# One attention stage split over two passes: scatter, its eviction and the output projection one pass later

### What does this kernel compute?

```python
logits = sigmoid(xw @ Wr)                      # xw: windows of 256 normalised tokens
topk_I = first token and the 63 best others    # per window and head (6 heads)
Xg     = xw[topk_I]                            # gather
Q, K, V = split(Xg @ Wqkv)
attn   = softmax(Q @ K.T / 4) @ V
attn   = attn * topk_vals
pre    = attn @ Wo
scat   = zeros.at[topk_I].add(pre)             # scatter back to the 256 tokens
x      = x + scat @ projW.T + projb
x      = x + qlinear(relu(qlinear(layernorm(x), W1, b1)), W2, b2)
```

### Which lines change?

Stage B ends after the attention output has been split. A new stage S, one pass later, does the scatter, the eviction and the output projection of that unit. On PE the scatter stands behind the transposes of the first layer's input and ahead of the second layer, and the projection behind the second half of the bilinear product. On ACT the eviction of the scatter stands behind that of prt. The stages D, C and E come one pass later than before, and the pipeline has one pass more at its end.

```diff
 # schedule (all stages of the main loop; head and tail likewise)
-                    slot(g * GU + k, "LNPQRABDCE")
+                    slot(g * GU + k, "LNPQRABSDCE")
...
-            slot(UNITS + LEAD + 3, "E")
+            slot(UNITS + LEAD + 4, "E")
 # scalar
-                u, b, c, e = z - LEAD, z - LEAD - 1, z - LEAD - 3, z - LEAD - 4
+                u, b, y, c, e = z - LEAD, z - LEAD - 1, z - LEAD - 2, z - LEAD - 4, z - LEAD - 5
...
                     evac(prt[:].rearrange("p i q -> p (i q)"), bank[3][:, 0:384], prt_evac)
+                if "S" in on:
+                    act.wait_ge(at_done, y + 1)
+                    evac(ats[0:C, :], bank[4][0:C, :], at_evac)
                 if "C" in on:
                     act.wait_ge(xt2_done, c + 1)
...
                     hidden(2)
-                if "B" in on:
-                    act.wait_ge(at_done, b + 1)
-                    evac(ats[0:C, :], bank[4][0:C, :], at_evac)
 # vector
-                u, b, d, c = (z - LEAD - k for k in range(4))
+                u, b, d, c = (z - LEAD - k for k in (0, 1, 3, 4))
 # tensor
                     last.then_inc(xt2_done, 1)
+                if "S" in on:
+                    pe.wait_ge(att_split, y + 1)
+                    pe.wait_ge(selt_ready, y + 1)
+                    prior(pe, x2_done, y)
+                    for m in range(M6):
+                        dst = bank[4][32 * (m % 3):32 * (m % 3) + 32, m // 3 * TOK:(m // 3 + 1) * TOK]
+                        for n, part in enumerate((att_h, att_l)):
+                            last = T.matmul(dst, part[:, m].rearrange("p a d -> p (a d)"), selt[:, m, :],
+                                            start=n == 0, stop=n == 1)
+                    last.then_inc(at_done, 1)
                 if "E" in on:
...
                 if "A" in on:
                     bilinear(u, 1)
+                if "S" in on:
+                    pe.wait_ge(at_evac, y + 1)
+                    for t in range(4):
+                        last = T.matmul(bank[4][:, t * C:(t + 1) * C], ats[:, t * 128:(t + 1) * 128], wop[:],
+                                        start=True, stop=True)
+                    last.then_inc(y1_done, 1)
...
                     first_layer(c, 2)
-                if "B" in on:
-                    pe.wait_ge(att_split, b + 1)
-                    pe.wait_ge(selt_ready, b + 1)
-                    prior(pe, x2_done, b)
-                    for m in range(M6):
...
-                    last.then_inc(at_done, 1)
...
                     last.then_inc(post_done, 1)
-                if "B" in on:
-                    pe.wait_ge(at_evac, b + 1)
-                    for t in range(4):
...
-                    last.then_inc(y1_done, 1)
```

More of the change, by code:

```diff
@@ L231, in schedule @@
             slot(3 * GU + 1, "LNPQRAB", q=2)
[L232 to L235, removed]
-            with eng.Fori(4, GROUPS - 1) as g:
[L237 to L241, removed]
-                for k in range(5, GU):
-                    slot(g * GU + k, "LNPQRABDCE")
@@ L244, in schedule @@
[L244 to L261, removed]
@@ L262, in schedule @@
-            slot(UNITS + LEAD, "BDCE")
-            slot(UNITS + LEAD + 1, "DCE")
-            slot(UNITS + LEAD + 2, "CE")
-            slot(UNITS + LEAD + 3, "E")
+            slot(3 * GU + 2, "LNPQRABS", i=2, r=1)
+            slot(3 * GU + 3, "LNPQRABSD", a=2, f=1)
+            slot(3 * GU + 4, "LNPQRABSDC", p=1)
+            slot(3 * GU + 5, "LNPQRABSDCE")
+            run(3 * GU + 6, 4 * GU, "LNPQRABSDCE")
+            with eng.Fori(4, GROUPS - 1) as g:
+                slot(g * GU, "LNPQRABSDCE", s=g - 1)
+                slot(g * GU + 1, "LNPQRABSDCE", q=g - 1)
+                slot(g * GU + 2, "LNPQRABSDCE", i=g - 1, r=g - 2)
+                slot(g * GU + 3, "LNPQRABSDCE", a=g - 1, f=g - 2)
+                slot(g * GU + 4, "LNPQRABSDCE", p=g - 2)
+                for k in range(5, GU):
+                    slot(g * GU + k, "LNPQRABSDCE")
@@ new lines, in schedule @@
+            slot(UNITS - GU, "NPQRABSDCE", s=GROUPS - 2)
+            slot(UNITS - GU + 1, "NPQRABSDCE", q=GROUPS - 2)
+            slot(UNITS - GU + 2, "NPQRABSDCE", i=GROUPS - 2, r=GROUPS - 3)
+            slot(UNITS - GU + 3, "NPQRABSDCE", a=GROUPS - 2, f=GROUPS - 3)
+            slot(UNITS - GU + 4, "NPQRABSDCE", p=GROUPS - 3)
+            run(UNITS - GU + 5, UNITS - 1, "NPQRABSDCE")
+            slot(UNITS - 1, "NQRABSDCE")
+            slot(UNITS, "NRABSDCE", s=GROUPS - 1)
+            slot(UNITS + 1, "NRABSDCE", q=GROUPS - 1)
@@ new lines, in schedule @@
+            slot(UNITS + 2, "NRABSDCE", i=GROUPS - 1, r=GROUPS - 2)
+            slot(UNITS + 3, "NRABSDCE", a=GROUPS - 1, f=GROUPS - 2)
+            slot(UNITS + 4, "NRABSDCE", p=GROUPS - 2)
+            run(UNITS + 5, UNITS + GU + 2, "NRABSDCE")
+            slot(UNITS + GU + 2, "NRABSDCE", r=GROUPS - 1)
+            slot(UNITS + GU + 3, "NABSDCE", f=GROUPS - 1)
+            slot(UNITS + GU + 4, "NABSDCE", p=GROUPS - 1)
+            run(UNITS + GU + 5, UNITS + LEAD - 1, "NABSDCE")
+            slot(UNITS + LEAD - 1, "ABSDCE")
@@ L267, in metaformer_layer @@
+            slot(UNITS + LEAD, "BSDCE")
+            slot(UNITS + LEAD + 1, "SDCE")
+            slot(UNITS + LEAD + 2, "DCE")
+            slot(UNITS + LEAD + 3, "CE")
+            slot(UNITS + LEAD + 4, "E")
         block = ctx.enter_context(nc.Block())
@@ L326, in slot @@
                     stage(u + 1)
-                    if "C" in on:
+                    if "D" in on:
                         sp.wait_ge(selt_ready, u - 2)
@@ L332, in slot @@
                 if "E" in on:
-                    prior(sp, stored, 32 * (u - 4))
+                    prior(sp, stored, 32 * (u - 5))
                     apart(sp)
-                    sp.wait_ge(out_done, u - 3)
+                    sp.wait_ge(out_done, u - 4)
                     apart(sp)
                     for w in range(2):
-                        sp.dma_start(window_of(out_v, u - 4, w), part_of(u - 4, w)).then_inc(stored, 16)
+                        sp.dma_start(window_of(out_v, u - 5, w), part_of(u - 5, w)).then_inc(stored, 16)
                 if "L" in on:
@@ L401, in slot @@
                     attach_sigmoids(a)
-                e, d, n = z - LEAD - 4, z - LEAD - 2, z + 1
+                e, d, n = z - LEAD - 5, z - LEAD - 3, z + 1
                 norm = "P" in on or "D" in on
@@ L914, in slot @@
                     last.then_inc(post_done, 1)
-                if "B" in on:
-                    pe.wait_ge(at_evac, b + 1)
-                    for t in range(4):
-                        last = T.matmul(bank[4][:, t * C:(t + 1) * C], ats[:, t * 128:(t + 1) * 128], wop[:],
-                                        start=True, stop=True)
-                    last.then_inc(y1_done, 1)
                 if "Q" in on:
```

### What did one profiled run look like?

How to read it: one execution, slowest core, us unless ns; L and a number is a source line. 1 busy time by engine, 2 the same in 40 slices (tenths; PEclk the granted TensorE clock), 3 DMA queues, 4 the chain that set the end, 5 groups by cost and what they waited for, 6 DMA issues and landing times.

```text
span 7011.3 us, 233100 instructions
## 1 busy us (share of the span) xinstructions
PE 5745.2 (82%) x60782; PEld 4483.9 (64%) x60782; DVE 6422.4 (92%) x21679; ACT 5290.5 (75%) x14314; POOL 4909.3 (70%) x7537
## 2 busy tenths in 40 slices
PE   5888888888888888888888888888888888888887
PEld 3666666666666666666666666666666666666666
DVE  4999999999999999999999999999999999999987
ACT  3777777777777777777777777777777777777777
POOL 7767766777777777767677777677776777776754
PEclk9999999999999999999999999999999999999998
DMA  2222222222222222222222222222222322222221
GB/s 63 87 87 85 88 86 83 88 85 88 86 85 86 87 87 87 87 85 85 87 88 86 87 86 85 87 87 86 86 86 84 88 85 88 86 85 86 87 74 61
DMA packets 520252, 594.32 MB, mean 85 GB/s; under 512 B 69072, under 2 KB 445104, under 8 KB 518864
## 3 DMA queue, kind: packets, MB, share of 16 engines
q1 hardware_dynamic: 518864, 577.85, 27.4%
HBM read 340.48 MB, written 116.79 MB: 65 GB/s over the span
## 4 chain that ended last, share of the span: by engine, by line
DVE 35%; issue 23%; PE 15%; ACT 10%; POOL 6%; DMA 4%; SPq 4%; DVEq 3%; POOLq 1%; ACTq 0%
PE bank L821 5%; DVE sel L644 5%; DVE gain L729 4%; DVE att_h L738 4%; DVE att L732 4%; PE bank L857 4%; ACT xg L467 3%; DVE hb L657 3%; DVE selt L721 2%; ACT vs L518 2%; DMA xr<-in_x 2%; DVE top L632 2%; DVE vals L637 2%; ACT prt L467 2%; PE bank L918 2%
## 5 line engine op out<-in xcount | busy, mean ns | idle before, releaser
L408 POOL TENSOR_TENSOR z<-y,b2q 128x384 f16<-128x384 f16 x576 | 525.8, 913 | 1571.0 <-ACT y L467 1571.0
L467 ACT ACTIVATE hq<-hb 128x512 fp8e5<-128x512 f16 x1728 | 1070.7, 622 | 263.9 <-DVE hb L657 262.5
L821 PE MATMUL bank<-sel,nx_u 128*102 128x384 f16 x4608 | 971.1, 360 | 328.9 <-issue 244.3
L783 PE MATMUL bank<-xg,bilin 102*102 102x128 f32 x6912 | 991.5, 280 | 0.7 <-ACT xg L467 0.7
L467 ACT ACTIVATE h<-bank 128x512 f16<-128x512 f32 x1728 | 972.5, 600 | 4.5 <-PE bank L810 1.3
L821 PEld LDWEIGHTS bank<-sel,nx_u 128*102 128x102 f16 x4608 | 595.9, 139 | 588.5 <-issue 414.8
L644 DVE TENSOR_TENSOR sel<-iota,pos_t 128x768 f16<-128x768 f16 x1152 | 898.5, 818 | 0.0
L783 PEld LDWEIGHTS bank<-xg,bilin 102*102 102x102 f32 x6912 | 809.5, 169 | 60.4 <-issue 1.3
L657 DVE TENSOR_SCALAR hb<-h,b1q 128x512 f16<-128x512 f16 x1728 | 837.9, 486 | 6.1 <-ACT h L467 6.1
L795 PE MATMUL bank<-gs,xg 102*64 102x81 f32 x13824 | 756.3, 245 | 16.0 <-issue 16.0
L884 PE MATMUL bank<-selt,att_h 128*32 128x256 f16 x3456 | 305.5, 284 | 566.1 <-DVE att_l L741 566.0
(11 more groups left out here) (97 smaller groups left out, 15264.9 us busy)
## 6 DMA issues: line engine op xcount, KB each, us to landing
pos_b<-pos_scratch SPq DMA_DIRECT2D x1152, 192.0 KB, 3.4
nx_u<-nx SPq DMA_DIRECT2D x576, 204.0 KB, 2.2
xr<-in_x SPq DMA_DIRECT2D x1152, 96.0 KB, 2.4
out<-xr SPq DMA_DIRECT2D x1152, 96.0 KB, 2.2
pos_scratch<-posr SPq DMA_DIRECT2D x72, 48.0 KB, 1.7
w1f<-in_w_t SPq DMA_DIRECT2D x1, 144.0 KB
w2f<-in_w_t SPq DMA_DIRECT2D x1, 144.0 KB
iota<-in_iota SPq DMA_DIRECT2D x1, 96.0 KB
```

The lines of the kernel that those rows point to most:

```text
L408: nc.gpsimd.tensor_tensor(z16[:], y16[:], b2q[:].unsqueeze(1).broadcast_to([128, 4, C]), ALU.add)\
L467: nc.scalar.activation(dst, src, ACT.Copy, saturate=False if dst.dtype == f8 else None).then_inc(done, 1)
L783: last = T.matmul(bank[k][0:CX, n * 2 * KEEP:(n + 1) * 2 * KEEP], bilin[:, h, :], by_window[:, h % 2, :, h // 2, :], start=True, stop=True)
L821: last = T.matmul(bank[k][0:CX, 0:HEADS * KEEP], nx_u[:, n % 2, 2 * k + n // 2, :], sel[:, k, n // 2].rearrange("p j h -> p (j h)"), start ...
```

### How fast was the old version?

| what | before |
|---|---|
| median of 3 runs | 7027.28 us (7017.33 to 7029.62) |
| span of the profiled execution | 7011.3 us |
| busy VectorE (DVE) | 6422.4 us, 92% |
| busy TensorE (PE) matmuls | 5745.2 us, 82% |
| busy ScalarE (ACT) | 5290.5 us, 75% |
| busy GpSimd (POOL) | 4909.3 us, 70% |
| chain that ended last | DVE 35%, issue 23%, PE 15%, ACT 10%, POOL 6% |

### What happened to the run time?

Change in run time: +3.3%.

The changed kernel takes 7256.78 us (median, 7251.15 to 7261.41) against 7028.45 us for the kernel before on the same chip (four runs): a ratio of 1.0332, 95% interval 1.0317 to 1.0347. It is slower by 3.3%. The range of the prediction began at 7260 us, 1.0331 of the 7027.28 us known then, so the result lies on its low edge: 3 us under it as a time, just on it as a ratio. The single number, 7430 us, was 173 us too high.

The account below looks back on a forecast made before the run. VectorE was taken to bound the steady passes. 0.75 us in some 552 passes (414 us), less in already late passes, plus about 10 us of drain, was taken as 400 us on 7027.28 us: 7430 us, range 7260 to 7570.

Parts of the forecast that it names:

- VectorE as the bound, without slack at the reciprocal: Steady passes: VectorE bounds them; in a plain pass the reciprocal's matmuls end at 3549.18, VectorE's work before it at 3549.19.
- The scatter's early place costs 0.75 us a pass, 414 us in all: TensorE before the second layer: scatter waits for the residual addition, delaying the reciprocal's matmuls 0.75 us in some 552 passes.
- The output projection comes behind them and costs the chain nothing: TensorE's output projection, behind the matmuls for the reciprocal: no cost to the chain was counted.
- The way to the other side: TensorE without its late wait meets the next pass sooner, removing most of VectorE's 48.1 us; about 6860 us; faster: 0.13.

### Why was the prediction right on the side and too high in size?

The forecast was 7430 us, from one cost: TensorE's scatter, moved to an early place in a pass, delays the matmuls that VectorE's reciprocal (the first step of the softmax's normalisation) waits for. Measured were 7256.78 us.

- **Main cause.** The change put two pieces of TensorE's work ahead of work that other engines wait for, and removing either hindrance wins more than the whole loss of 228 us. With the second layer put ahead of the scatter, so that TensorE's 0.97 us of waiting for the residual addition is filled, the changed kernel fell from 7256.78 to 6994.68 us. With the output projection alone put back to the end of the pass, it fell to 6851.24 us. Against them stands a gain that the new place of the scatter's eviction brings. Step by step, as ratios to the kernel before: scatter early alone 1.0581 (7422.64 us), its eviction early as well 0.9757 (6851.24 us), the projection early as well 1.0332 (7256.78 us). In points of a per cent that is +5.8, then -8.2, then +5.8. The prices hold for this order of steps. The prediction had only the first of the three; that its number came near is in part luck, since the two that it left out go opposite ways.

- **VectorE as the bound, without slack at the reciprocal: right for the kernel before.** VectorE's wait there rose from 328.5 to 469.5 us over the run, and from 17 to 72 stretches between 3000 and 4000 us. A plain pass, from one gather to the next, grew from 10.90 us (3533.48 to 3544.38) to 11.39 us (3572.57 to 3583.96). In the changed kernel VectorE is no longer the clear bound: it is busy 83% instead of 92% of the span, and TensorE leads the chain that ended last, with 29% against VectorE's 15%.

- **The scatter's early place costs 0.75 us a pass, 414 us in all: right in mechanism, too large for a plain pass.** The prediction let the scatter start when the residual addition ends and added up the listed lengths of what follows, 2.54 us to the reciprocal's matmuls. In a plain pass of the changed kernel it is 2.32 us (3586.48 to 3588.80), and the reciprocal waits 0.55 us instead of 0.75: the groups overlap at their ends, as where the second layer is listed with 0.68 us and the transposes start 0.52 us behind its start. The scatter's own 0.53 us was read from a row that has only its six matmuls with the high part (305.5 us); the six with the low part have another (301.0 us), and the two overlap. It came out right all the same: the second layer starts 0.55 us behind the scatter. The scatter alone moved early cost 406 us (7422.64 against 7016.23), and the agreement with 414 is partly luck: the reciprocal's wait grew by 289 us, selt, VectorE's 0/1 matrix for the next scatter, waited 95 us for the scatter, and TensorE's granted clock was lower (0.90 against 0.96 in the same stretch). With the scatter issued twice the changed kernel took 7483.93 us, 0.41 us more a pass for 0.43 us of added matmuls: at that place TensorE's time is the pass's time.

- **"The output projection comes behind them and costs the chain nothing": wrong.** The prediction followed the chain to the reciprocal and stopped. It goes on: the projection (1.03 us) stands in front of the network's first layer, ScalarE waits for that layer to evict h, and VectorE's hb (bias and ReLU of the layer) waits for h. The wait at hb rose from 6.1 to 344.1 us. With the projection put back alone it fell to 110.0 us, the reciprocal's wait by another 99 us, and the time by 405 us.

- **VectorE's instructions keep their lengths: wrong, and unsaid.** The sum added waits to fixed durations. VectorE's busy time fell by 363 us. Two small instructions behind the reciprocal grew shorter, gain from 658 to 172 ns and att_l (the low part of the attention output) from 1026 to 388; hb grew from 486 to 644. GpSimd instructions at the same moment hold them up, and the change moves GpSimd: ScalarE's extra eviction stands ahead of the one that GpSimd's z (the second layer's bias addition) waits for. In a plain pass z started 0.03 us ahead of the reciprocal before, and 0.45 us behind it in the changed kernel. Two kernels with scatter early and projection late, which differ only in the place of the eviction, show what that is worth: with it late gain and att_l took 665 and 1025 ns and the kernel 7422.64 us; with it early 170 and 395 ns and 6851.24 us. VectorE's busy time makes 415 of these 571 us (6403.8 against 5988.8); TensorE's granted clock, 0.908 against 0.962 over the run, may have a part in the rest. With GpSimd's z and the residual addition behind it cut to a quarter in the kernel before, gain took 172 ns and the kernel 6497.39 us instead of 7016.23 us. In the changed kernel this relief is what brought an addition of 611 us of VectorE's idle time down to 248 us of span.

- **The way to the other side**, TensorE freed of its late wait and meeting the next pass sooner: not seen. The 566 us of waiting for att_l went, 476 us of waiting for the residual addition came, and the wait for sel (VectorE's 0/1 matrix for the gather) ahead of the gather rose from 75 to 354 us: TensorE ends its pass earlier, and VectorE is not there yet. A time near the 6860 us of this way did come, 6851.24 us with the projection late, but by shorter VectorE instructions (busy 5988.8 instead of 6422.4 us), with the reciprocal still waiting 371 us.

### What carries over to other kernels?

Before moving work to an earlier place in an engine's order, write down who waits for each instruction that it then stands in front of, and follow that chain past the first consumer until it comes back to the bounding engine; a wait that the bounding engine did not feel at the end of a pass can cost it time at the start. If the wait can't be avoided, put ready work of the same engine in front of it. Where VectorE bounds and GpSimd is busy, compare the mean duration of each VectorE instruction with its shortest: a small instruction several times too long may be a collision with GpSimd, to be looked for in the timeline, and here one ScalarE eviction put at an earlier place, which starts GpSimd's chain half a microsecond later, took 415 us off VectorE's busy time.

### What did the runs show of the hardware that was not expected?

- An instruction of six elements a partition on VectorE takes 0.17 us alone and 0.66 us beside a GpSimd addition of 128x384. It goes the other way too: with the projection put back, GpSimd's fix on eight elements took 1.24 us beside VectorE's two comparisons that make sel, and 0.23 us in a plain pass of the changed kernel, where it was over 0.13 us after they began.
- Shortening two GpSimd additions (0.91 to about 0.37 us each) took 519 us, 7.4%, off the kernel before, in whose waits from 3000 to 4000 us VectorE never waits for GpSimd. Such a collision shows as busy time, not as a wait, so the views of waits are silent on it.
- TensorE's granted clock differed with the order of its work: over the run 0.908 with the scatter alone early, 0.948 in the changed kernel and 0.962 with the projection put back, beside 546, 354 and 36 us of waiting for sel ahead of the gather. That waiting alone does not set it: with the scatter issued twice it was again 354 us, and the clock 0.960. A gather of eight matmuls took 1.48 us in most passes, and 2.77 us where the granted clock was 0.50, the lower of its two levels (1.2 instead of 2.4 GHz). With the scatter alone early, TensorE had stood idle for 4.39 us ahead of one such slow gather (3571.53) and for 1.28 us ahead of another (3596.86), but also for 1.33 us ahead of a fast one (3584.71).
- Slow gathers are where the kernel before lost time at the reciprocal: from 3000 to 4000 us it waited in none of the 67 passes with a gather of 1.5 us, and 44.9 of its 48.1 us stand in 16 passes with a gather of 1.8 us or more.
